# Attention scores: the negative maxima written into the score banks by ScalarE in 26 of 32 steps of a head

**Profile.** The page is one execution under the profiler, slowest core; times in us unless marked ns, Lnnn a source line. Parts: engine busy times, 40 slices in busy tenths (PEclk is TensorE's granted clock), DMA queues, the critical chain, the costliest instruction groups (busy, mean ns, idle before and its releaser), DMA issues.

```text
span 4602.6 us, 67601 instructions
## 1 busy us (share of the span) xinstructions
PE 4363.0 (95%) x25656; PEld 2581.1 (56%) x25656; DVE 3227.0 (70%) x4408; ACT 2179.2 (47%) x3539; POOL 2726.2 (59%) x1215
## 2 busy tenths in 40 slices
PE   7999999999999999999999999969999897999898
PEld 5455454454554544545545455447777675777665
DVE  5777877777778777777787777446665455666455
ACT  5445444444444444444444444436666344666442
POOL 2867667677676676776776866834554233454332
PEclk7999999999999999999999999979999998999999
DMA  2000000000000000000000000010000100000001
GB/s 78 7 11 10 11 11 6 11 15 7 11 15 7 11 6 13 13 7 11 15 7 11 6 16 7 1 60 1 0 1 1 38 1 19 1 1 1 0 1 37
DMA packets 81402, 55.75 MB, mean 12 GB/s; under 512 B 48532, under 2 KB 71016, under 8 KB 81128
## 3 DMA queue, kind: packets, MB, share of 16 engines
q1 hardware_dynamic: 81128, 51.92, 4.2%
HBM read 30.66 MB, written 4.19 MB: 8 GB/s over the span
## 4 chain that ended last, share of the span: by engine, by line
PE 70%; DVE 11%; ACT 9%; POOL 5%; issue 4%; DMA 1%; POOLq 1%; SPq 0%; ACTq 0%; DVEq 0%
PE psum L1576 18%; PE psum L1588 16%; PE psum L1543 8%; PE psum L1758 6%; POOL accp L760 3%; PE psum L1520 3%; PE psum L1888 2%; PE psum L1804 2%; PE psum L1528 2%; PE psum L1818 2%; ACT lp L1001 2%; DVE mx L1188 2%; PE psum L1607 2%; PE psum L1901 2%; PE psum L1795 2%
## 5 line engine op out<-in xcount | busy, mean ns | idle before, releaser
L760 POOL TENSOR_TENSOR accp<-accp,prob 128x1024 f32<-128x1024 f32 x704 | 1769.2, 2513 | 431.3 <-ACT prob L925 349.6
L925 ACT ACTIVATE prob<-psum 128x1024 f32<-128x1024 f32 x1024 | 1017.6, 1025 | 1449.4 <-PE psum L1576 1440.2
L1188 DVE TENSOR_REDUCE mx<-psum 128x1 f32<-128x512 f32 x1984 | 1275.7, 684 | 403.3 <-PE psum L1543 360.8
L1588 PE MATMUL psum<-prob,vv 128*64 128x512 f32 x4096 | 992.3, 605 | 0.0
L1543 PE MATMUL psum<-kh,qh 64*128 64x512 f32 x2048 | 495.1, 473 | 38.6 <-DVE mx L1188 31.3
L1588 PEld LDWEIGHTS psum<-prob,vv 128*64 128x64 f32 x4096 | 248.6, 136 | 490.8 <-issue 420.5
L791 POOL TENSOR_TENSOR lp<-lp,lrcp 128x1024 f32<-128x1024 f32 x128 | 242.6, 1895 | 450.7 <-DVE lrcp L1348 450.7
L1543 PEld LDWEIGHTS psum<-kh,qh 64*128 64x128 f32 x2048 | 205.1, 185 | 505.9 <-DVE mx L1188 425.3
L1576 PE MATMUL psum<-nm,one 64*128 64x512 f32 x2048 | 428.3, 408 | 14.5 <-ACT prob L925 6.9
L1576 PE MATMUL psum<-qh,kh 64*128 64x512 f32 x2048 | 412.0, 391 | 0.0
L1576 PE MATMUL psum<-qh,kl 64*128 64x512 f32 x2048 | 411.7, 391 | 0.0
(11 more groups left out here) (217 smaller groups left out, 6832.8 us busy)
## 6 DMA issues: line engine op xcount, KB each, us to landing
kl<-kl SPq DMA_DIRECT2D x64, 256.0 KB, 3.8
wqk<-L_attn_Wq SPq DMA_DIRECT2D x64, 64.0 KB, 2.0
rot_l<-const_rot SPq DMA_DIRECT2D x2, 2048.0 KB, 8.9
out<-lpT SPq DMA_DIRECT2D x32, 128.0 KB, 1.7
wqkv_l<-L_ffn_wqkv SPq DMA_DIRECT2D x4, 768.0 KB, 9.9
w_l<-L_ffn_w SPq DMA_DIRECT2D x4, 618.0 KB
wqk<-L_attn_Wk SPq DMA_DIRECT2D x32, 64.0 KB, 2.0
wv_p<-L_attn_Wv SPq DMA_DIRECT2D x16, 128.0 KB, 2.3
```

The costliest lines, as they stand in the source:

```text
L760: pool.tensor_tensor(acc_p[cp][:], first[:], prob[kt % PRING][:], ALU.add).then_inc(pool_sum, 1)
L925: act.activation(prob[t % PRING][:], psum[:, S_BANK + 2 * (t % 2):S_BANK + 2 * (t % 2) + 2, :].rearrange("p a b -> p (a b)"), ACT.Exp, sca ...
L1188: dve.tensor_reduce(mx4[:, e, qt, c:c + 1], ps, AX_X, ALU.max).then_inc(ring_free, 1)
L1588: mm = pe.matmul(psum[j * DH:(j + 1) * DH, O_BANK, :], vv[:, kt, s * DH:(s + 1) * DH], prob[t % PRING][:, j * T:(j + 1) * T], start=(kt == ...
```

**Old kernel.**

| | us |
|---|---|
| median of 3 runs | 4602.03 (4600.99 to 4605.74) |
| the profiled execution, its own time | 4604.39 |
| its span | 4602.6 |
| TensorE busy | 4363.0 (95%) |
| VectorE busy | 3227.0 (70%) |
| GpSimd busy | 2726.2 (59%) |
| ScalarE busy | 2179.2 (47%) |
| mean granted TensorE clock | 0.977 of full speed |

**Reference program.**

```python
pattern = jnp.einsum('bhid,bhjd->bhij', k, q) * scale   # i: key, j: query
prob = jax.nn.softmax(pattern, axis=-2)                 # over the keys
out = jnp.einsum('bhis,bhid->bhsd', prob, v)
```

**Change tried.** The row of negative maxima is also written to DRAM, 16 x 128 values, and read back broadcast to all 128 partitions, into two tiles of 128 x 1024, one for each half of the queries. In steps 4 to 31 without 26 and 27, ScalarE copies the tile into the step's pair of score banks after the exponential of step t - 2; TensorE then leaves out the first pair of products and accumulates the other three on what stands in the banks. The other 6 steps of a head are as before.

```diff
+SEEDED = tuple(t for t in range(4, STEPS) if t not in (26, 27))
...
+        nm_all = [sb(f"nm_all{i}", [P, 2 * T], at=att) for i in range(CP)]
...
+        nm_in, seed_done = [sem(f"nm_in{i}") for i in range(CP)], sem("seed_done")
+        row_out = sem("row_out")
...
+        nm_rows = nc.dram_tensor("nm_rows", (KT, P), F32, kind="Internal").ap()
...
+            def spread_max(G, first=False):
+
+                sp.dma_start(nm_rows, nmx[:].bitcast(F32)).then_inc(row_out, 16)
+                sp.wait_ge(row_out, G * 16 + 16)
+                for cp in range(CP):
+                    if not first:
+                        sp.wait_ge(seed_done, (G - 1) * len(SEEDED) + sum(t < (cp + 1) * KT for t in SEEDED))
+                    for e in range(2):
+                        row = nm_rows[e * (KT // 2) + cp * (T // P):e * (KT // 2) + (cp + 1) * (T // P), :].rearrange("(o t) p -> o (t p)", o=1)
+                        sp.dma_start(nm_all[cp][:, e * T:(e + 1) * T], row.broadcast_to([P, T])).then_inc(nm_in[cp], 16)
...
                 store_turned(rb, place(which, 0, "turn"), 1)
+                spread_max(head_index(p, 1))
                 if which != LAST:
                     double_low(head_index(p + 1, 0), 0)
                     store_turned(rb, place(which, 1, "turn"), 0)
+                    spread_max(head_index(p + 1, 0))
...
             store_max(0)
+            spread_max(0, first=True)
...
+            def seed(G, t):
+                cp = t // KT
+                act.wait_ge(exp_done, G * STEPS + t - 1)
+                act.wait_ge(nm_in[cp], G * 32 + 32)
+                act.activation(psum[:, S_BANK + 2 * (t % 2):S_BANK + 2 * (t % 2) + 2, :].rearrange("p a b -> p (a b)"), nm_all[cp][:], ACT.Copy).then_inc(seed_done, 1)
+
             def exps(G):
...
                                    ACT.Exp, scale=float(ATT_SCALE)).then_inc(exp_done, 1)
+                    if t + 2 in SEEDED:
+                        seed(G, t + 2)
                     if t == KT + 1:
                         read_out(G, 0)
...
                 dve.wait_ge(mrow, G * 32 + 32)
+                dve.wait_ge(row_out, G * 16)
                 dve.tensor_scalar(nmx[:], ps[0:KT, 0:P], -1.0, None, ALU.mult).then_inc(ring_free, count)
...
                 cp, kt = divmod(t, KT)
-                if t >= 2:
+                seeded = t in SEEDED
+                if seeded:
+                    pe.wait_ge(seed_done, G * len(SEEDED) + SEEDED.index(t) + 1)
+                elif t >= 2:
                     pe.wait_ge(exp_done, G * STEPS + t - 1)
                 keys = slice(kt * P, (kt + 1) * P)
                 cols = slice(cp * T, (cp + 1) * T)
-                parts = ((one[:], nm[s]), (kh[s][:, keys], qh[s]), (kl[s][:, keys], qh[s]), (kh[s][:, keys], ql[s]))
+                parts = (() if seeded else ((one[:], nm[s]),)) + ((kh[s][:, keys], qh[s]), (kl[s][:, keys], qh[s]), (kh[s][:, keys], ql[s]))
                 for n, (left, right) in enumerate(parts):
                     for e in range(2):
                         mm = pe.matmul(psum[:, S_BANK + 2 * (t % 2) + e, :], left[half(e)], right[half(e), cols],
-                                       start=(n == 0), stop=(n == len(parts) - 1))
+                                       start=(n == 0 and not seeded), stop=(n == len(parts) - 1), skip_group_check=seeded)
```

**Forecast.** TensorE was taken to bound the kernel, with ScalarE becoming the limit of plain groups after the change. Savings of 28 us in output groups and 46 us in other seeded groups made 74 us less: 4528 us, range 4455 to 4625.

**After the run.** Faster: a run takes 1.8% less time than it did.

The changed kernel takes 4520.51 us (median of 4 runs, 4518.39 to 4520.63) against 4603.83 us of the kernel before, run beside it (4600.99 to 4605.74). The ratio is 0.982, with a 95% interval of 0.9805 to 0.9834. So 83 us were saved, of the 191 us that the 832 removed pairs of products take on TensorE at 0.23 us each.

What follows compares the result with a forecast made beforehand.

Steps and rivals of the forecast that it cites:

- TensorE sets the pace.: Attention stage before the change: TensorE was said to be the limit, busy 34.03 of 35.00 us, with ScalarE at 12.99.
- A plain group takes 4.38 us and falls to 4.25.: Two-step groups without output products: 0.13 us saved in each of about 356 seeded ones, 46 us in all.
- ScalarE becomes the limit of a plain group at about 4.2 us.: Groups without output products: four ScalarE operations of 1.03 us plus small gaps, about 4.2 us, against TensorE's 3.92.
- GpSimd holds a plain group at 4.3 us.: GpSimd in the attention stage, said to be close behind: 26 additions a head, 69 us in 16 groups, 4.3 us each.
- Output groups keep the whole 0.46 us: Groups that also carry output products, 6.3 us long with ScalarE idle 4.35: about 60 x 0.46 = 28 us saved.
- Nothing for the broadcasts.: Broadcasts of the maxima, 1 MB a head, have until the next head's third step, so no time was counted.
- The slower case, copies exposed between exponentials.: Copy, products and exponential alternate with waits exposed: a plain group takes 4.7 us, total 4688 us; chance of slower 0.17.

**Why the prediction was right in the total, and where its steps missed.**

The forecast was 74 us less and 83 us were measured. The direction and the size held; the first limit it named, TensorE, held for part of the groups only, and two terms of the sum missed in opposite ways, so that some of the agreement is luck.

**Main cause of the outcome.** The removed products were worth time only where TensorE did not have to wait for VectorE's reductions anyway. With the products left out and nothing put in their place, the kernel fell by 105 us (4600 to 4495), not by their 191. In 12 of the 32 groups (two steps each) of a pair of heads three couples of maxima products (the plain scores of the next head, which VectorE reduces) are interleaved with the score products of two steps; the other groups have two or fewer. Each couple waits for a bank that the reductions of the couple before must free, 1.37 us from couple to couple, and the score products between two couples run in that time whether they are four pairs (1.23 us with the couple) or three (1.00). Eight of these groups took 5.05 us before and 4.93 to 5.07 after; the other four took other times, three of them near VectorE's reciprocal of the sums. With all copies in place they fell when the reductions were shortened: to 4.52 us with half of the columns read and 4.25 with a quarter, each in most of the eight, for 4443 and 4384 us in all where the changed kernel took 4520. Half reads alone did not bring back the missing time: with them in both kernels the change saves 64 us, not 83, since the round of 1.12 us is then still longer than the 1.00 us of three pairs, while TensorE's 1.23 set the kernel before, and since the group with the reciprocal and the switch between heads lengthened by 0.50 and 1.03 us.

**"TensorE sets the pace."** True of the groups with two couples, 4.38 us before. It was not true of those with three: TensorE's own work from couple to couple was 1.23 us (0.92 of products and 0.31 of a couple) and the reductions' round 1.37. The difference did not show as idle time, since the modelled ends of the matmuls cover it and TensorE reads as busy. Halving the reductions in the kernel before took these groups from 5.05 to 4.63 us and saved 88 us in all, which TensorE alone as the limit would not have allowed. The hint was in the page of before: 425.3 us in which weight loads for these couples waited for VectorE.

**"A plain group takes 4.38 us and falls to 4.25."** This is the term that missed most. All groups without output products were taken to be alike, and 0.13 us was charged to each. Those with two couples gained 0.36 us, nearly three times as much; those with three gained 0.04 on average (eight of them in a pair of heads, 0.33 us together). That the two errors nearly cancelled was luck.

**"ScalarE becomes the limit of a plain group at about 4.2 us."** Right in kind, for the groups with two couples only, and mis-sized. They take 4.02 us with copies and 3.91 without. Two copies and two exponentials take 4.00 us from first start to next first start (2 x 1.04 + 2 x 0.96), as the ScalarE timeline of the changed kernel has it:

```profile
1479.48 1.01 ACT L951 ACTIVATE prob<-psum 128x1024 f32<-128x1024 f32 x1
1480.52 1.03 ACT L939 ACTIVATE psum<-nm_all 128x1024 f32<-128x1024 f32 x1
1481.49 1.01 ACT L951 ACTIVATE prob<-psum 128x1024 f32<-128x1024 f32 x1
1482.52 1.03 ACT L939 ACTIVATE psum<-nm_all 128x1024 f32<-128x1024 f32 x1
```

The copy's length, estimated at 1.03 us, came out at 1.029. Left with the products in place, copies and broadcasts cost nothing (ratio 0.9998); beside the removed products they hold about 20 us, the ratio of 0.982 less that of 0.9778 with the products left out alone. Nearly all of it lies in two of the groups with output products, not in the groups that ScalarE paces.

**"GpSimd holds a plain group at 4.3 us."** Wrong here: the groups with two couples went below that, and an average of 4.02 and 5.05 leaves GpSimd its 4.3. Halving its additions did not change the total (ratio 0.9826 against 0.982), though single groups moved both ways: one with output products fell from 6.69 to 5.82 us, and two with two couples rose from 4.02 to 4.7, where VectorE's own addition now started just behind GpSimd's, took 2.2 us instead of 1.4 and delayed the reductions. Once the reductions were halved, halving the additions too took 4443 us to 4348.

**"Output groups keep the whole 0.46 us", 28 us in all.** About right: the four stretches together fell from 26.63 to 24.46 us, 2.17 instead of 1.84, or 33 us over 15 pairs of heads. The gain was uneven, 0.06 us in one and 1.47 in another.

**"Nothing for the broadcasts."** Right: 34 MB more were read from memory, 64.21 instead of 30.66, and with copies and broadcasts added and all products kept the time did not move (ratio 0.9998).

**The slower case, copies exposed between exponentials.** It did not come about. TensorE's matmuls wait 5.0 us for copies in the whole run, their weight loads 37.5.

The 108 us that did not come, per pair of heads (26 x 0.46 / 2 = 5.98 us due to a head, 11.96 to a pair, 5.63 measured, so 6.33 lost): 3.35 in the eight groups of three couples, 1.6 in the four around VectorE's reciprocal of the sums, 0.54 in the five of two couples at ScalarE's pace, 0.2 in one further group and about 0.9 at the ends of heads, less 0.3 that the output groups gained beyond their due. The first is shown by the runs with shorter reductions. The 0.9 stays open: the switch from the second head of a pair takes 22.19 us instead of 21.46, and as long with the products left out and no copy or broadcast. For the groups around the reciprocal, the run with half additions beside half reads shows that GpSimd has a part (5.53 to 4.37 us); how it divides between GpSimd's chain and VectorE's additions slowed beside it was not tried.

**What to carry to other kernels.**

Before pricing work taken off a busy engine, sort the groups of the loop by what is interleaved in them, and measure the distance between the points that wait for another engine. Work that lies between two such points is worth nothing where their distance is set by the other engine's round, even where the busy share reads 95% and no gap is seen; starts of instructions, not their modelled ends, show it. Moving it to an engine that idles is cheap as long as that engine's own time per group stays under the pace. A run with the work simply left out, and one with its replacement added and nothing removed, bound such a trade from both sides before a line of it is tuned. A shortened stage that leaves the total as it was may have gained in one group and lost in another, so the groups are to be compared as well.

**What the runs showed of the hardware.**

VectorE's maximum over a PSUM bank took 685, 418 and 285 ns for 512, 256 and 128 columns, 1.04 ns a column and about 150 ns at the start. The Trainium skill's VectorE: DVE Perf Modes, in its section The TRN2 errata, gives 120 cycles and one a column at 0.96 GHz for reads of PSUM: by that page an estimate of 658, 392 and 258 ns. The slope agrees, and each measured time is some 27 ns longer.

ScalarE's copy of 128x1024 from SBUF into two PSUM banks takes 1029 ns, about as long as the exponential out of them (1016). An exponential behind a copy starts 0.96 us after the copy's start, some 0.06 us before the copy's end; a copy behind an exponential starts 1.04 us after the exponential's start, 0.03 us after its end.

A VectorE addition of two SBUF tiles takes 1.2 us at its shortest and up to 3.4 beside GpSimd. In the run with half reads one that starts at 1453.62 us, 0.09 us after a GpSimd addition, ends at 1457.00, 1.08 us after that addition ended at 1455.92. The Trainium skill's SBUF — State Buffer, in its section SBUF: two separate sides, tells that VectorE and GpSimd share a pair of ports, and that of a VectorE instruction with two SBUF inputs and a GpSimd one that reads SBUF the first to start holds the pair for its whole length while the other waits. This trace agrees: 2.30 us to the end of GpSimd's addition and 1.08 behind it, near the 1.2 us of an undisturbed addition, make the 3.38 of the row. Shorter reductions were not free in this respect: the mean of these additions went from 1633 ns in the changed kernel to 2492 with half reads. That they start at other moments, just behind an addition of GpSimd, is the likely reason; it was looked at in single places only.
